# A retention, transformer and MLP kernel: three stages written in another order, a normalisation joined to the retention

## The chip, the cores and the metric

The kernel runs on one core of a Trainium2 chip. The metric is the time of one execution on the device in microseconds (us). Five engines work side by side, each with its own list of instructions: TensorE (PE in the profile, its weight loads PEld), VectorE (DVE), ScalarE (ACT), GpSimd (POOL) and SyncE (SP), which issues DMAs here. They wait for one another by semaphores.

## What is computed

x is 8 sequences of 512 tokens with 128 features. `_layernorm` takes mean and variance over the features, without weights.

```python
xn = _layernorm(x, axis=-1)
x = x + _L0_attn_ref(xn, ...) + _L0_ffn_ref(xn, ...)
xn = _layernorm(x, axis=-1)
x = x + _L1_attn_ref(xn, ...) + _L1_ffn_ref(xn, ...)
```

`_L0_attn_ref` is a retention with 16 heads of width 8: q, k and v are products of xn, k is normalised in each head, and a state decays by gamma and grows by v times k at each token:

```python
k = _layernorm(k)
S = gamma * S + v_t[..., :, None] * k_t[..., None, :]
y_t = jnp.einsum('bhde,bhe->bhd', S, q_t)
```

`_L0_ffn_ref` is a transformer of 6 layers with 16 heads of width 64, local attention over windows of 32 tokens, and a gated MLP behind a normalisation:

```python
for i in range(DEPTH):
    x = attn_layer(shift_tokens(x), Wqkv[i], q_scale[i], k_scale[i], Wo[i]) + x
    x = ffn_layer(shift_tokens(x), ln_g[i], ln_b[i], W1[i], b1[i], W2[i], b2[i]) + x
```

`_L1_attn_ref` is full attention with 16 heads, and `_L1_ffn_ref` an MLP whose weights are rounded to -1, 0 and 1, with a gelu and a normalisation over its 512 hidden features between the two products:

```python
h = jax.nn.gelu(jnp.einsum('btd,hd->bth', x, absmean(W_fc)), approximate=False)
h = layernorm(h, ln_w, ln_b)
return jnp.einsum('bth,dh->btd', h, absmean(W_proj))
```

## The kernel before

Features lie on the 128 partitions, tokens along the row; a sequence is one block of 512 columns, which is also the width of a PSUM bank (there are eight). `program` runs the stages one after another: load of x (2 MB), `layernorm_stage` "a", `retention_stage`, a store of the sum so far (`kept`), `transformer_stage`, a reload of `kept`, a second `layernorm_stage`, `softmax_stage`, `mlp_stage`. Each stage is a block in which every engine has its own list, and the next block begins when all are through.

`layernorm_stage` goes over the eight sequences in loops: mean by a product with `ones`, centring on VectorE, square on ScalarE, variance by a second product, root on ScalarE, reciprocal on VectorE.

`retention_stage` is written as a pipeline of passes u, four to a sequence (b, p = divmod(u, 4)). On TensorE a pass has `score(u)`, `weigh(u - 1)` and at one pass of each sequence a step for the next one: `rows` (k and v with tokens on the partitions, two items of 512 columns), `across`, `columns` (q or k with features on the partitions), `output`, `states` (the sums of each chunk of 64 tokens, in two banks). Two banks PG take all these items in turn; `order` lists them, and `emptied(pe, ...)` waits until the item two places earlier has been read. For `state` that reader is VectorE's `recur` (L450 and L453), seven operations that make the running states; for `rows` (L346) of the next sequence this is the wait on `state_done`. ScalarE's `copy_rows`, `square`, `copy_q`, `deviation` (a root, L507), `copy_k` and VectorE's `inverse`, `sum_squares`, `values` stand around them.

`transformer_stage` has 6 layers x 8 sequences x 4 tiles of 128 tokens = 192 tiles, one to a period t. In each period a hand-written list on every engine takes steps of several tiles: on TensorE `score(t)` (L1354 the mask, L1361 64 small products), `project(t + 2, i)` (L1319, three passes each: a product in high and low parts), `turn_max` (L1371), `weigh(t - 1)` (L1404, 64 small products), `shift`, `weights_across` (L1388, the transposed weights), `turn_result` (L1413), `project_v` (L1319), `turn_qk` (L1421, four turns), `output` (L1431, every other period). The MLP of a sequence j has its steps in one of four periods each; `job(t, behind)` gives the sequence whose tiles ended so many periods ago, or none: `mean` (L1438), `variance`, `hidden` (three pieces), `mlp_output`. What goes through a transposing product or a small sum uses two banks PT in turn; the list `turns` says which and in what order, and `emptied` waits for the copy of the turn two places earlier. ScalarE makes most of those copies (L1677 of `pt`, L1684 of the result, L1695 of q and k, L1663 of the maxima, `tr_mt`), in its own order; VectorE reads those of `mean` (L1584) and of the outputs.

`mlp_stage` first cuts the weights, then loops over the sequences for the hidden product (L1866) and gelu (L1935), and then loops over them for mean (L1874), centring (L1919), square (L1941), variance (L1880), root (L1944), reciprocal (L1921), scaling (L1925), affine (L1949) and product (L1886).

## Time and profile before

| what | value |
|---|---|
| median of 3 runs (lowest to highest) | 5069.25 us (5062.0 to 5087.86) |
| profiled execution | 5103.3 us, span 5101.5 |
| busy TensorE, weight loads | 4206.7 (82%), 2795.4 (55%) |
| busy VectorE, ScalarE, GpSimd | 2997.8 (59%), 2678.9 (53%), 2320.4 (45%) |
| granted TensorE clock, mean | 0.937 of full speed |
| load of x and first normalisation | 0 to 61.4 us |
| retention | 61.4 to 290.3 |
| transformer, first mask of tile 0 to last | 334.7 to 4199.1 |
| second normalisation, softmax stage | about 4254 to 4870 |
| last MLP | 4870 to 5101.5 |

The rows of one profiled execution stand below; its time lies 34 us above the median of the runs. Busy times of engines overlap. A row of a timeline that ends in [3.91 <-DVE x L453] says that the engine stood idle for 3.91 us and that VectorE's instruction of line 453 released it.

### The profile page before, as it was taken

What the parts mean: (1) busy time and instruction counts of PE and PEld (TensorE: products, weight loads), DVE (VectorE), ACT (ScalarE), POOL (GpSimd) and SP (SyncE); (2) the same over time, 40 slices, a digit from 0 to 9 for tenths busy, and PEclk for the clock granted to TensorE, in tenths of its full rate; (3) what the DMA queues carried; (4) which work ended last, traced back from release to release, by engine and by line L of the source; (5) the groups of instructions that cost most, each with busy time, mean ns of one, the idle gap of its engine ahead of it and who ended that gap; (6) DMA issues with size and microseconds to landing.
All of it is one profiled execution on the core that took longest, in us unless ns stands there. A gap on an engine that the chain in (4) does not pass through costs nothing. (4 is left out here: it accounts for less than half of the span.)

```text
span 5101.5 us, 160385 instructions
## 1 busy us (share of the span) xinstructions
PE 4206.7 (82%) x69250; PEld 2795.4 (55%) x69442; DVE 2997.8 (59%) x4429; ACT 2678.9 (53%) x4886; POOL 2320.4 (45%) x2090
## 2 busy tenths in 40 slices
PE   4868888888888888888888888888888884688866
PEld 2646666666666666666666666666666661222222
DVE  4446565666566666666656665666566554577624
ACT  4235555555555555555555555556555552466643
POOL 0245555555555555555555555555555541111000
PEclk6779999999999999999999999999999996699878
DMA  0022222222222222222222232222222221211000
GB/s 21 3 76 78 57 60 59 61 73 57 62 61 60 75 63 56 67 60 74 56 64 57 56 88 52 61 56 62 65 58 58 59 58 34 31 30 26 14 9 12
DMA packets 161947, 271.56 MB, mean 53 GB/s; under 512 B 40004, under 2 KB 49220, under 8 KB 159972
## 3 DMA queue, kind: packets, MB, share of 16 engines
q1 hardware_dynamic: 161256, 261.39, 20.3%
q8 instruction: 551, 9.03, 0.8%
q14 instruction: 140, 1.15, 0.1%
HBM read 23.96 MB, written 4.19 MB: 6 GB/s over the span
## 5 line engine op out<-in xcount | busy, mean ns | idle before, releaser
L1262 POOL TENSOR_TENSOR tr_qm<-tr_qm,tr_qn 128x1024 f32<-128x1024 f32 x384 | 912.7, 2377 | 816.1 <-DVE tr_qn L1536 816.1
L1651 ACT ACTIVATE tr_sqr<-ps 128x512 f32<-128x512 f32 x768 | 457.8, 596 | 1017.7 <-PE ps L1319 985.8
L1256 POOL TENSOR_TENSOR tr_qm<-tr_qm,tr_rn 128x1024 f32<-128x1024 f32 x384 | 722.7, 1903 | 15.0
L1553 DVE TENSOR_REDUCE tr_nmx<-ps 128x8 f32<-128x512 f32 x384 | 247.5, 686 | 699.8 <-PE ps L1361 678.1
L1533 DVE TENSOR_TENSOR tr_qm<-ps,tr_rope 128x512 f32<-128x512 f32 x768 | 527.3, 687 | 187.7 <-ACT tr_sqr L1651 180.2
L1319 PE MATMUL ps<-tr_whi,tr_xhi 128*128 128x512 f32 x1152 | 557.0, 484 | 48.1 <-POOL tr_wlo L1277 28.0
L1536 DVE TENSOR_TENSOR tr_qn<-ps,tr_rope 128x512 f32<-128x512 f32 x768 | 522.9, 681 | 0.0
L1421 PE MATMUL ps<-ident,tr_qm 128*128 128x128 f32 x3072 | 433.0, 281 | 71.3 <-ACT tr_kt L1695 58.4
L1319 PE MATMUL ps<-tr_wlo,tr_xhi 128*128 128x512 f32 x1152 | 470.4, 408 | 0.4 <-issue 0.3
L1319 PE MATMUL ps<-tr_whi,tr_xlo 128*128 128x512 f32 x1152 | 469.3, 407 | 0.0
L1544 DVE TENSOR_REDUCE tr_ss<-tr_sqr 128x16 f32<-128x1024 f32 x384 | 452.4, 1210 | 0.0
L1421 PEld LDWEIGHTS ps<-ident,tr_qm 128*128 128x128 f32 x3072 | 338.2, 141 | 198.6 <-ACT tr_kt L1695 104.2
L864 DVE TENSOR_REDUCE sm_nmax<-ps 128x1 f32<-128x512 f32 x512 | 320.5, 683 | 172.4 <-PE ps L788 172.4
L1431 PE MATMUL ps<-tr_ot,tr_wo 128*128 128x256 f32 x1536 | 357.2, 385 | 19.5 <-ACT tr_qt L1695 18.7
L921 ACT ACTIVATE sm_pt<-ps 128x512 f32<-128x512 f32 x512 | 275.8, 600 | 169.5 <-PE ps L799 169.1
L1670 ACT ACTIVATE tr_pw<-ps 128x1024 f32<-128x1024 f32 x192 | 197.2, 1027 | 318.6 <-PE ps L1379 318.6
L1404 PE MATMUL ps<-tr_v,tr_pt 64*32 64x64 f32 x24576 | 309.5, 225 | 63.5 <-issue 62.4
L1361 PE MATMUL ps<-tr_kt,tr_qt 64*32 64x64 f32 x24576 | 315.7, 225 | 42.3 <-issue 42.3
L1361 PEld LDWEIGHTS ps<-tr_kt,tr_qt 64*32 64x32 f32 x24576 | 277.3, 105 | 128.6 <-issue 125.2
L1404 PEld LDWEIGHTS ps<-tr_v,tr_pt 64*32 64x32 f32 x24576 | 263.2, 105 | 127.9 <-issue 115.1
L1319 PEld LDWEIGHTS ps<-tr_whi,tr_xhi 128*128 128x128 f32 x1152 | 223.8, 194 | 190.3 <-issue 128.9
L1431 PEld LDWEIGHTS ps<-tr_ot,tr_wo 128*128 128x128 f32 x1536 | 283.9, 190 | 77.1 <-ACT tr_qt L1695 41.4
(216 smaller groups left out, 7411.0 us busy)
## 6 DMA issues: line engine op xcount, KB each, us to landing
tr_v<-tr_tv SPq DMA_DIRECT2D x1152, 128.0 KB
tr_v<-tr_tv SPq DMA_DIRECT2D x672, 64.0 KB
tr_wraw<-in_tr_wqkv SPq DMA_DIRECT2D x6, 1536.0 KB, 6.6
tr_xs<-xa SPq DMA_DIRECT2D x48, 128.0 KB, 2.6
tr_xf<-xa SPq DMA_DIRECT2D x48, 128.0 KB, 2.6
tr_xs<-xa SPq DMA_DIRECT2D x48, 127.8 KB, 3.6
tr_xf<-xa SPq DMA_DIRECT2D x48, 127.8 KB, 3.6
sm_qs<-sm_hi SPq DMA_DIRECT2D x64, 64.0 KB
```

Source lines behind the costliest of these rows:

```text
L864: nc.vector.tensor_reduce(nmax[:, q % 2, r * TPS + i:r * TPS + i + 1], PM[n % RING], AX.X, ALU.max, negate=True).then_inc(max_done, 1)
L1256: nc.gpsimd.tensor_tensor(x, x, rn[:, n % 2, i, :].unsqueeze(2).broadcast_to([128, HEADS, DH]), ALU.mult).then_inc(scaled, 1)
L1262: nc.gpsimd.tensor_tensor(x, x, qn[:, 2 * i:2 * i + 2, :], ALU.add).then_inc(add_done, 1)
L1319: last = nc.tensor.matmul(out, x[:, par, tokens], wt[:, col:col + CH], start=(k == 0), stop=(k == 2))
L1361: last = nc.tensor.matmul(PS[e][wi * WIN:(wi + 1) * WIN, hp * 2 * WIN:(hp + 1) * 2 * WIN], qt[r, hp, wi * WIN:(wi + 1) * WIN], kt[r, hp, t ...
L1404: last = nc.tensor.matmul(PV[f][wi * WIN:(wi + 1) * WIN, cols], pt[r, e, i, wi * WIN:(wi + 1) * WIN], v2[r, n % 2, wi, cols], start=True, ...
L1421: last = nc.tensor.transpose(bank(("qk", n, i))[:, a * 128:(a + 1) * 128], qm[:, n % 2, i, a * 128:(a + 1) * 128], ident[:, :])
L1431: last = nc.tensor.matmul(bank(("wo", h))[:, 0:2 * TILE], wo[:, a, :], ot[:, a, :], start=(a == 0), stop=(a == PAIRS - 1))
L1533: nc.vector.tensor_tensor(heads(qm[:, n % 2, i, :]), heads(PK[i % 2]), cos.unsqueeze(1).broadcast_to([128, 8, DH]), ALU.mult)
L1536: nc.vector.tensor_tensor(qn[:, i, :].rearrange("p (h a d) -> p h a d", a=2, d=DH // 2), swapped, sin.rearrange("p (a d) -> p a d", a=2).u ...
L1544: nc.vector.tensor_reduce(ss[:, n % 2, i, :], sqr[:, 2 * i:2 * i + 2, :].rearrange("p a (h d) -> p (a h) d", d=DH), AX.X, ALU.add).then_in ...
L1651: nc.scalar.activation(sqr[:, i, :], PK[i % 2], ACT.Square).then_inc(sq_done, 1)
```

## The change

1. `layernorm_stage` "a" is gone. SP loads x by sequences in the retention's block, the first ahead of the constants. The retention's passes begin at -2 x PASSES, and the normalisation of sequence b + 2 is spread over the passes: `mean` and `variance` on TensorE (two more items on the PG banks), `center` and `correction` on VectorE, `square_x` and `inverse_deviation` on ScalarE (Ln and Exp in place of root and reciprocal, with a table load written by hand), `normalize` (one step of Newton and the scaling) on GpSimd. `rows` waits for it. SP stores each sequence of `kept` when its residual is added.
2. Two copies on ScalarE (`copy_states`) take the chunk sums out of their banks; `recur` reads the copy, and the next item on these banks waits for the copies.
3. In the transformer the steps have another order on every engine. `turn_result` comes a period later (t - 2) and ahead of `shift`; `weigh` stands behind all four projections; `turn_qk` stands among `hidden` and `project_v`; `mean` and `variance` stand at the end of the period; the MLP's steps come a period later, the output projection too.
4. `mlp_stage` is a pipeline of periods with three sequences in flight. The hidden product is made in two passes of high and low part of x; Ln and Exp and a step of Newton replace root and reciprocal; the weight `lnw` goes into `wp`, the bias `lnb` through `wp` into one column `shift`; the mean is taken from a sum of pairs that GpSimd makes; each sequence is stored when it is ready. `softmax_stage` is as it was.

The core of the diff:

```diff
-        LOADS = 16 * 11
+        LOADS = 16 * 12
-        for u in range(-PASSES, TOTAL + 2):
+        for u in range(-2 * PASSES, TOTAL + 2):
+            if p == 0 and is_seq(b + 2):
+                order.append(("mean", b + 2, 0))
+            if p == 1 and is_seq(b + 2):
+                order.append(("var", b + 2, 0))
...
             elif what == "state":
-                pe.wait_ge(state_done, (CHUNKS - 1) * (b + 1) - k)
+                pe.wait_ge(gain_read, 2 * b + k + 1)
...
+                load_x(0)
...
+                for b in range(1, SEQS):
+                    load_x(b)
+                for b in range(SEQS):
+                    sp.wait_ge(added, b + 1)
+                    sp.dma_start(kept[:, b * L:(b + 1) * L], xr(b)).then_inc(stored, 16)
...
+                def normalize(b):
+                    pool.wait_ge(var_read, b + 1)
+                    nc.gpsimd.tensor_tensor(cor[:, :], cor[:, :], rst[:, :], ALU.mult).then_inc(refined, 1)
...
+                    nc.gpsimd.tensor_scalar(cor[:, :], cor[:, :], -0.5, 1.5, ALU.mult, ALU.add).then_inc(refined, 1)
...
+                    nc.gpsimd.tensor_tensor(cor[:, :], cor[:, :], rst[:, :], ALU.mult).then_inc(refined, 1)
...
+                    nc.gpsimd.tensor_tensor(xn(b), xn(b), cor[:, :], ALU.mult).then_inc(normed, 1)
...
+                    if p == 2 and is_seq(b + 2):
+                        normalize(b + 2)
...
+                def mean(b):
+                    emptied(pe, "mean", b, 0)
+                    x_loaded(pe, b)
+                    nc.tensor.matmul(bank("mean", b, 0), ones[:, :], xr(b), start=True, stop=True).then_inc(item_done, 1)
...
                 def rows(b, k):
                     emptied(pe, "kv", b, k)
+                    if k == 0:
+                        pe.wait_ge(normed, b + 1)
...
-                        src = bank("state", b, n % 2)[:, n // 2 * 128:(n // 2 + 1) * 128]
+                        src = gain[:, n % 2, n // 2 * 128:(n // 2 + 1) * 128]
...
+                def inverse_deviation(b):
+                    act.wait_ge(item_done, use[("var", b, 0)] + 1)
+                    if b:
+                        act.wait_ge(normed, b)
+                    nc.scalar.activation(rst[:, :], bank("var", b, 0), ACT.Ln, bias=eps[:, 0:1]).then_inc(lnv_done, 1)
+                    act.wait_ge(lnv_done, b + 1)
+                    nc.scalar.activation(rst[:, :], rst[:, :], ACT.Exp, scale=-0.5).then_inc(rst_ready, 1)
+
+                def copy_states(b):
+                    act.wait_ge(item_done, use[("state", b, 1)] + 1)
+                    if b:
+                        act.wait_ge(state_done, (CHUNKS - 1) * b)
+                    for f, n in ((0, 4 * 128), (1, 3 * 128)):
+                        nc.scalar.activation(gain[:, f, 0:n], bank("state", b, f)[:, 0:n], ACT.Copy).then_inc(gain_read, 1)
...
-            return (t - 1) // 2 if is_tile(t - 1) and t % 2 == 0 else None
+            return (t - 2) // 2 if is_tile(t - 2) and t % 2 == 1 else None
...
+            if is_tile(t - 2):
+                turns += [("on", t - 2, 0), ("on", t - 2, 1)]
...
+                def hidden(i):
+                    pe.wait_ge(lo_ready, i + 1)
+                    for j in range(MT):
+                        if i:
+                            pe.wait_ge(gelu_done, MT * (i - 1) + j + 1)
+                        wj = wt[:, j * 128:(j + 1) * 128]
+                        nc.tensor.matmul(bank(j), wj, xhi[:, i % 2, :], start=True, stop=False)
+                        nc.tensor.matmul(bank(j), wj, xlo[:, i % 2, :], start=False, stop=True).then_inc(fc_done, 1)
...
+                for t in range(PERIODS):
+                    if t and is_seq(t):
+                        hidden(t)
+                    if is_seq(t - 1):
+                        mean(t - 1)
+                    if is_seq(t - 2):
+                        output(t - 2)
+                        variance(t - 2)
...
+                    if is_seq(t):
+                        gelu(t)
+                    if is_seq(t - 1):
+                        square(t - 1)
+                    if is_seq(t - 2):
+                        nc.scalar.preload_act_table_set("natural_log_exp_and_others")
+                        inverse(t - 2)
```

TensorE's order in a transformer period that has `mean`, from behind the projections to the next period's `score`, before (`tr_pw` are the weights, `tr_on` the result, `tr_qm` q and k, `tr_whi` and `tr_wlo` the parts of the weights):

```order
L1438 MATMUL ps<-tr_xf,ones 128x512
L1388 MATMUL ps<-ident,tr_pw 128x128 x8
L1413 MATMUL ps<-ident,tr_on 128x128 x8
L1319 MATMUL ps<-tr_whi,tr_xhi 128x512
L1319 MATMUL ps<-tr_whi,tr_xlo 128x512
L1319 MATMUL ps<-tr_wlo,tr_xhi 128x512
...
L1421 MATMUL ps<-ident,tr_qm 128x128 x16
L1354 MATMUL ps<-tr_mask,tr_identb 128x512 x2
L1361 MATMUL ps<-tr_kt,tr_qt 32x64 x64
```

and now, from `weigh` on (the line numbers are the changed kernel's: L1519 `weigh`, L1503 `weights_across`, L1536 `turn_qk`, L1434 `project_v`, L1558 `variance`, L1546 `output`, L1469 the mask):

```order
L1519 MATMUL ps<-tr_v,tr_pt 32x64 x64
L1503 MATMUL ps<-ident,tr_pw 128x128 x8
L1536 MATMUL ps<-ident,tr_qm 128x128 x8
L1434 MATMUL ps<-tr_whi,tr_xhi 128x512
L1434 MATMUL ps<-tr_whi,tr_xlo 128x512
L1434 MATMUL ps<-tr_wlo,tr_xhi 128x512
L1536 MATMUL ps<-ident,tr_qm 128x128 x8
...
L1558 MATMUL ps<-tr_xsq,ones 128x512
L1546 MATMUL ps<-tr_ot,tr_wo 128x256 x8
L1469 MATMUL ps<-tr_mask,tr_identb 128x512 x2
L1476 MATMUL ps<-tr_kt,tr_qt 32x64 x64
```

The turns of the result have left this stretch, the four turns of q and k are two and two with `project_v` between and behind them, `weigh` has come into it, and the mask stands behind `project_v` and what follows and no longer behind the turns.

ScalarE's order in the retention, one sequence of the steady loop, before (`ret_krs` is the root of `deviation`, `ret_kz` the copies of k):

```order
L496 ACTIVATE ret_kv<-ps 128x512
L533 ACTIVATE ret_y<-ps 128x4x64 x2
L496 ACTIVATE ret_kv<-ps 128x512
L503 ACTIVATE ret_ksq<-ret_kv 128x512
L515 ACTIVATE ret_q<-ps 128x512
L541 ACTIVATE ret_po<-ps 128x512
L507 ACTIVATE ret_krs<-ret_krs,eps 128x64
L523 ACTIVATE ret_kz<-ps,ret_pick 128x512 x4
```

and now (L614 the copies of the chunk sums, L599 `square_x`, L592 the root, L605 and L607 Ln and Exp, L679 the table load by hand):

```order
L614 ACTIVATE ret_gain<-ps 128x512
L614 ACTIVATE ret_gain<-ps 128x384
L581 ACTIVATE ret_kv<-ps 128x512
L639 ACTIVATE ret_y<-ps 128x4x64 x2
...
L588 ACTIVATE ret_ksq<-ret_kv 128x512
L599 ACTIVATE ret_xsq<-xa 128x512
...
L592 ACT_TABLE_LOAD
L592 ACTIVATE ret_krs<-ret_krs,eps 128x64
L679 ACT_TABLE_LOAD
L605 ACTIVATE ret_rst<-ps,eps 128x512
L607 ACTIVATE ret_rst<-ret_rst 128x512
L629 ACTIVATE ret_kz<-ps,ret_pick 128x512 x4
```

The copies of the chunk sums stand at the head, the square of the next sequence but one behind that of k, and two table loads with Ln and Exp between the root and the copies of k.

## Rows read from the trace of the kernel before

**Rows 1.** Windows by stage: span, busy PE, PEld, DVE, ACT, POOL, clock, DMA, GB/s

```profile
0.00:61.40 61.40, 17.36 (x32) 6.59 (x32) 36.39 (x27) 31.06 (x32) 0.21 (x4) 0.76 0.10 35
61.40:290.30 228.90, 170.76 (x4432) 129.54 (x4432) 98.72 (x186) 60.53 (x121) 45.87 (x32) 0.75 0.04 14
...
334.70:4199.10 3864.40, 3377.59 (x61599) 2418.28 (x61789) 2363.54 (x3447) 2134.11 (x3911) 2157.77 (x1967) 0.98 0.24 62
...
4870.00:5101.50 231.50, 141.95 (x259) 56.64 (x258) 80.19 (x93) 82.87 (x120) 0.00 (x0) 0.83 0.03 11
```

**Rows 2.** Waits of PE in the transformer: waiter, releaser, total us, times, longest

```profile
PE ps L1354 <- ACT tr_qt L1695: 96.4, 97, 1.0
PE ps L1388 <- DVE tr_xc L1584: 75.7, 47, 1.8
PE ps L1404 <- issue: 62.4, 78, 3.5
PE ps L1421 <- ACT tr_kt L1695: 58.4, 190, 0.3
PE ps L1361 <- issue: 42.3, 23, 2.4
PE ps L1413 <- ACT tr_pt L1677: 40.3, 142, 0.3
...
PE ps L1431 <- ACT tr_qt L1695: 18.7, 95, 0.2
```

**Rows 3.** Windows of two transformer periods of the same kind, columns as in rows 1

```profile
805.86:829.60 23.74, 20.73 (x332) 14.68 (x333) 11.85 (x18) 9.68 (x20) 11.87 (x14) 0.93 0.16 42
890.40:910.16 19.76, 18.91 (x332) 14.05 (x333) 11.85 (x18) 9.68 (x20) 11.88 (x14) 1.00 0.19 47
```

**Rows 4.** Timeline of retention: start us, us, engine, line, operation, [idle before <-releaser]

```profile
70.19 3.75 PE L346 MATMUL ps<-ret_wkv,xa 128*128 128x256 f32 x8 [40.45 <-DVE ret_wkv L462]
...
76.67 0.29 ACT L552 ACTIVATE ret_kdec<-ret_lng,ret_left 128x16 f32<-128x16 f32 x1
...
82.48 0.23 DVE L426 TENSOR_TENSOR ret_kg<-ret_krs,ret_kdec 128x64 f32<-128x64 f32 x1
...
188.44 2.27 DVE L453 SCALAR_TENSOR_TENSOR ret_state<-ret_state,ret_over,ps 128x128 f32<-128x128 f32 x6
...
190.76 2.07 PE L346 MATMUL ps<-ret_wkv,xa 128*128 128x256 f32 x4 [3.91 <-DVE ret_state L453]
...
196.64 1.08 PE L346 MATMUL ps<-ret_wkv,xa 128*128 128x256 f32 x4
...
201.60 1.27 POOL L254 TENSOR_TENSOR ret_qd<-ret_q,ret_qdec 128x512 f32<-128x512 f32 x1 [17.41 <-ACT ret_q L515]
...
202.84 2.07 POOL L272 TENSOR_TENSOR ret_held<-ret_state,ret_blocks 128x896 f32<-128x896 f32 x1
203.24 1.75 DVE L426 TENSOR_TENSOR ret_kg<-ret_krs,ret_kdec 128x64 f32<-128x64 f32 x1
```

**Rows 5.** The last MLP: ScalarE's timeline, and a piece of the chain

```profile
4891.51 1.28 ACT L1935 ACT_TABLE_LOAD   x1 [1.38 <-PE ps L1866]
4892.80 2.06 ACT L1935 ACTIVATE ml_hid<-ps 128x512 f32 x4
...
5077.20 3.45 PE ps L1874 x8
```

**Rows 6.** Timeline of one transformer period, engines mixed, columns as in rows 4

```profile
2009.07 0.30 PE L1371 MATMUL ps<-ident,tr_nmx 128*128 128x128 f32 x1
...
2009.72 0.25 ACT L1663 ACTIVATE tr_mt<-ps 32x128 fp32r<-32x128 f32 x1
...
2039.78 0.40 PE L1319 MATMUL ps<-tr_whi,tr_xhi 128*128 128x512 f32 x1
...
2040.01 0.40 PE L1319 MATMUL ps<-tr_whi,tr_xlo 128*128 128x512 f32 x1
...
2040.48 1.03 PE L1421 MATMUL ps<-ident,tr_qm 128*128 128x128 f32 x8
```

More of the change, by code:

```diff
@@ L32 @@
 LN_EPS = 1e-5
-FIRST = 1
 DEPTH = 6
@@ L1293, in _ @@
                 for t in range(FIRST_PERIOD, PERIODS):
+                    if job(t, 4) is not None:
+                        layer_norm(job(t, 4))
                     if is_tile(t + 1):
@@ new lines, in mean, with variance @@
+                def mean(i):
+                    pe.wait_ge(gsum_done, i + 1)
+                    if i:
+                        pe.wait_ge(centered, MT * i)
+                    for k in range(2):
+                        last = nc.tensor.matmul(bank(4), ones4[:, :], gs[:, i % 2, k, :], start=(k == 0), stop=(k == 1))
+                    last.then_inc(mean_done, 1)
+                def variance(i):
+                    pe.wait_ge(ssum_done, i + 1)
+                    if i:
+                        pe.wait_ge(cor_ready, i)
+                    for k in range(2):
+                        last = nc.tensor.matmul(bank(5), ones4[:, :], ss[:, k, :], start=(k == 0), stop=(k == 1))
+                    last.then_inc(var_done, 1)
@@ new lines, in output @@
+                def output(i):
+                    pe.wait_ge(centered, MT * (i + 1))
+                    if i >= 2:
+                        pe.wait_ge(scaled_out, i - 1)
+                    for j in range(MT):
+                        last = nc.tensor.matmul(bank(6 + i % 2), wp[:, j, :], g[:, i % 3, j, :],
+                                                start=(j == 0), stop=(j == MT - 1))
+                    last.then_inc(proj_done, 1)
+                pe.wait_ge(asum_done, 1)
+                nc.tensor.matmul(bank(5)[:, 0:2], ones4[:, :], asum[:, :], start=True, stop=True).then_inc(gamma_done, 1)
@@ new lines, in _ @@
+                pe.wait_ge(cut_ready, 1)
+                hidden(0)
+                pe.wait_ge(cut_ready, 2)
+                for j in range(MT):
+                    last = nc.tensor.matmul(bank(4)[:, 0:1], wp[:, j, :], lnb[:, j:j + 1], start=(j == 0),
+                                            stop=(j == MT - 1))
+                last.then_inc(shift_done, 1)
+                pe.wait_ge(scaled, 1)
+                for t in range(PERIODS):
+                    if t and is_seq(t):
[5 more added lines that the diff above has]
+                        variance(t - 2)
@@ new lines, in _ @@
+                dve.wait_ge(shift_done, 1)
+                link(nc.vector.tensor_copy(shift[:, :], bank(4)[:, 0:1]))
+                nc.vector.tensor_tensor(wp[:, :, :], wp[:, :, :], lnw[:, :].unsqueeze(2).broadcast_to([128, MT, 128]),
+                                        ALU.mult).then_inc(scaled, 1)
+                for t in range(PERIODS):
+                    if is_seq(t - 2):
+                        sum_squares(t - 2)
+                    if is_seq(t - 1):
+                        center(t - 1)
+                    if is_seq(t - 3):
+                        final(t - 3)
+                    if is_seq(t - 2):
+                        correction(t - 2)
```

517 lines of the change are left out of this document (306 added, 211 removed).

## The prediction

> **What bounds the kernel now.** First the table of windows by stage [rows 1]: normalisation with the load of x, 61.4 us; retention, 228.9; the transformer's 191 periods, 3864.4 (20.2 a period); the last MLP, 231.5. The reader should see that TensorE is busy for 3377.6 of the 3864.4 us in the transformer, so it is the bound there and its idle 487 us are all that a new order can win, while in the other three no engine reaches 75% of its window: they are bound by chains from engine to engine. Retention's clock of 0.75 is a mean of both levels (1.2 and 2.4 GHz).
>
> Then TensorE's waits inside the transformer [rows 2]. Five of them are waits for a copy out of a bank or for a step of another engine that ended too late: the mask of `score` for ScalarE's last copy of q and k (96.4), `weights_across` for VectorE's centring, which reads the bank that `mean` filled between the two turns (75.7), the turns of q and k for the copy before (58.4), the turn of the result (40.3), the output projection (18.7). Together 289.5. Two are waits for nothing that the profile shows: inside `weigh` (62.4 in 78 stalls) and inside `score` (42.3 in 23), the two bursts of 64 small products. What such a stall costs is in two periods of one kind [rows 3]: 23.74 us at a clock of 0.93 with one, 19.76 at 1.00 without, so 3.98 for a gap of at most 2.4, the longest in `score`.
>
> **Retention.** Before, its first products start at 70.19, behind the stage of normalisation [rows 4]. The decay tables end at 76.67 + 0.29 = 76.96, which is 15.6 us after the stage begins at 61.4. After, that stage begins at about 1 us and has two more loads ahead of the tables (1 us, estimate): tables at 17.6. ScalarE's square of sequence 0 stands behind them: 0.6, variance on TensorE at the slow clock 1.7, Ln and Exp 1.3, correction 0.75, and four operations on GpSimd at 1.27 or less, 4.4: products from 26.4, that is -43.8. Two for mean and variance of sequence 1 in the same start: **-42**. In the steady loop `rows` loses its wait of 3.91 for the last of VectorE's sums (2.27 for six), and the idle that slows the clock: four of its products take 2.07 behind the wait, 1.08 a little later. I count 3.91 and 2.0 (this and as much in the burst that follows, an estimate). New there: two fp32 products for mean and variance (0.86 each from 3.45 for four [rows 5]), 1.0 for two table loads with Ln and Exp, ahead of `copy_k` in ScalarE's order, and 0.5 because `rows` waits for GpSimd's normalised x and for ScalarE's two copies of the chunk sums. 5.9 - 1.7 - 1.0 - 0.5 = 2.7 for seven sequences: **-19**. Bounds: -40 (the loop gains nothing) to -75 (nothing is added but the two products). SP's store of each sequence is queued behind loads alone and nobody waits for it until the end. The four GpSimd operations go ahead of `residual`, and its `decayed_k` stays ahead of them.
>
> **A rule against it.** VectorE's product of `kg` takes 0.23 alone and 1.75 while GpSimd multiplies `held` for 2.07 [rows 4], so the two lock each other out. The Trainium skill ("SBUF — State Buffer", section "Who interferes with whom") says that a VectorE operation with two inputs in SBUF and a GpSimd operation that reads SBUF exclude one another. The trace agrees. By that rule the new sums and refinements on GpSimd in the MLP would hold VectorE's sum of squares for up to 2.4 us a sequence (estimate), and the total would be 4657 and not 4638 if that stood on the path, within the forecast's own range and part of its chance.
>
> **Transformer.** The order of TensorE changes, and with it which copy stands between two turns of the same bank. What goes: the result is turned a period later, behind `turn_max`, so nobody waits for a copy of a result that ScalarE has just begun (40.3 out); mean and variance stand at the period's end, where VectorE's and ScalarE's steps for them are a period old (75.7 out); hidden and `project_v` stand between the turns of q and k (58.4 out); `project_v` of three passes at 0.23 each (from 2039.78 to 2040.01 [rows 6]) stands behind the last turn, and in every kind of period something more (hidden, mean, variance or the projection), together longer than the 1.0 that the mask waits today, so its 96.4 goes, and the projection's 18.7 with it. What comes: the first turn of q and k waits for the copy of `pt` as the result's did, 0.3 [rows 2]: 0.30 x 192 = 57.6. The second turn of the result waits for `copy_max`: that copy starts at 2009.72 and ends at 2009.97, the turn of the maxima ends at 2009.37, and the first turn of the result fills 0.52 of it (1.03 for eight): 0.22 x 192 = 42. 289.5 - 57.6 - 42 = **-190**. Bounds: nothing (all of it comes back, below) and -289. ScalarE, VectorE and GpSimd keep their work. GpSimd now starts a period with `layer_norm`, ahead of its refinement for the next tile: it is busy for 11.9 of 19.76 us [rows 3] and the turns of q and k, which need the refinement, stand in the period's second half, so I cost that at nothing; without that cover the turns would wait for its length. VectorE's `final` now stands behind four turns of rotation and ScalarE's `affine` behind the copies of the weights; what needs them comes a period later, or (`gelu`) behind the next copy. SP has the same copies of v in the same place; its loads of the next weights move by one period of a layer's 32.
>
> The stalls: `weigh` stood 1.7 us behind the burst of `score` (six passes at 0.235 and the turned maxima, 0.30 [rows 6]); now the turned result (1.03), the shift and six more passes stand between as well, about 4.9. If the bursts run out of instructions because the second comes on top of the first, the stalls in `weigh` go; those of `score` stay. I take 55 of 62.4 and nothing for the clock: **-55**. Bounds: 0, and 104.7 x 3.98 / 2.4 = -174, which has the slower clock in it.
>
> **MLP.** Before, one sequence after another goes through product, centring, square, variance, root, reciprocal, scaling, affine and product. After, three are in flight. Per sequence ScalarE has the cut of x 0.6, a table load 1.28, four gelu 2.06 [rows 5], a square as long, another load 1.28, Ln and Exp 1.3: 8.6. TensorE has eight passes at 0.235 [rows 6], 1.9, and eight fp32 products at 0.86, 6.9: 8.8. GpSimd has 1.27, about 2.4 for a sum twice as wide, and 3.2 of refinement: 6.9. I take 10 a sequence, since each hands to the next by semaphores and GpSimd locks VectorE out: 14 before the loop (loads and the cutting of weights, as now), 7 x 10, and 22 for the last chain: 106, against 231.5: **-125**. Bounds: -95 (14 a sequence) and -140 (8).
>
> A table load takes 1.28 and the next operation starts 1.29 after the load's start [rows 5]. The Trainium skill ("ScalarE: Activation LUTs", section "What ACT_TABLE_LOAD costs") adds about 1.38 us of drain to each switch; the row shows none. By it the loads in retention and the MLP (30 in all, of which half stand on the path, estimate) would cost some 20 us more: 4660, again within the forecast's own range.
>
> **The sum.** -42 - 19 - 190 - 55 - 125 = -431. The profiled execution took 5103.3 us (span 5101.5), so 4672 in such an execution; the median, 5069.25, is 34 lower: 4638, called **4640**. The bad ends of all terms but the 190, which is (A), add 21 + 55 + 30 = 106, and the good ends of all but the stalls, which are (B), take off 14 + 99 + 15 = 128: the forecast's own range is 4510 to 4745.
>
> **The rivals.**
> (A) *The waits come back at the two banks.* ScalarE copies in order, and the new order puts `pt`, `qk`, the gates and the values on two banks in turn. Any copy that is late by as much as today's 0.3 at each of three or four more turns in a period gives back 190: 4830. For it: 524 waits for ScalarE's copies, of at most 1.0 us, stand in [rows 2] today, so its copies are just in time or just late everywhere. Against: ScalarE is busy for 9.68 of 19.76 us [rows 3]. Chance 0.12.
> (B) *All stalls go,* with the clock they cost: -174 and not -55: 4519. For it: the stall comes with a clock below 1.00 in [rows 3]. Against: `score` still issues its 64 products behind a mask as before. Chance 0.10.
> (C) *Slower: the supply of instructions becomes the bound.* The bursts stand elsewhere in the program and each stall costs 3.98 us. The change loses its 431 us from 108 more stalls on, somewhat over one in two periods; one in each of 192 periods gives 4638 + 764 = 5400. For it: 101 stalls in 384 bursts exist today and nothing in the profile tells what sets them. Against: the number of instructions per period does not change and the two bursts lie further apart. Chance 0.03.
> (D) *The copied chunk sums free nothing:* `rows` waits for ScalarE as long as for VectorE, 3.91 as now [rows 4]. Then the -19 becomes +22 by what is added (3.2 for seven): 4680, within the forecast's own range and part of its chance. For it: ScalarE has only one place in its order for them. Against: two copies take about 1.1 (estimate from four gelu in 2.06 [rows 5]) and six of the seven sums 2.27.
> Something between (A) and no change at all (one stage pays and the others do not, 4840 to 5094) has 0.04.
>
> **How the numbers follow.** The forecast has 0.71. The range 4500 to 4840 takes in (A) and (B) and leaves out (C), the case in between and the tails of the forecast. A measurement of this kernel tells about 0.5% (25 us) from no change. Faster by more than that: the forecast, (A), (B) and half of the case in between, 0.95; within: its other half, 0.02; slower: (C), 0.03.
>
> **What will show it.** In the windows: retention's first product at about 26 us and its stage about 61 us shorter in all with the normalisation; a mean period of about 18.9 us; the MLP in about 106. In the waits: the five groups of [rows 2] gone, the first turn of q and k at about 58 and the second of the result at about 42, the stalls in `weigh` below 10. I am wrong in mechanism if a wait for a copy in the transformer exceeds 100 us, if the stalls are more than before, or if `rows` in retention still waits 3 us a sequence.

## The result and the profile after

The changed kernel takes 4518.04 us in the median of 4 runs (4509.24 to 4525.85), before 5078.56 on the same chip: a ratio of 0.8897, 95% interval 0.886 to 0.8933, or 560 us less. The forecast was 4640, 431 less. The time lies in the range, at the low end of the forecast's own (4510 to 4745) and next to the 4519 of rival (B); whether for (B)'s reason is told below.

Both profiles are cut here at SP's first DMA of each block: normalisation with retention, transformer, second normalisation with softmax stage, last MLP. The columns are those of [rows 1]. Before:

```profile
0.00:290.30 290.30, 188.12 (x4464) 136.13 (x4464) 135.11 (x213) 91.59 (x153) 46.07 (x36) 0.75 0.05 18
290.30:4254.34 3964.04, 3430.80 (x62112) 2446.97 (x62304) 2393.30 (x3495) 2165.99 (x3956) 2186.12 (x1988) 0.97 0.24 62
4254.34:4871.59 617.25, 446.07 (x2416) 155.68 (x2416) 389.97 (x629) 338.48 (x657) 88.19 (x66) 0.83 0.16 27
4871.59:5101.50 229.91, 141.70 (x258) 56.64 (x258) 79.44 (x92) 82.87 (x120) 0.00 (x0) 0.83 0.03 12
```

and after, with the 191 periods of the transformer alone in the last row:

```profile
0.00:211.09 211.09, 160.89 (x4464) 116.77 (x4464) 110.69 (x205) 103.32 (x176) 81.54 (x68) 0.94 0.08 25
211.09:3788.41 3577.32, 3357.85 (x62304) 2391.35 (x62304) 2396.05 (x3495) 2183.46 (x3956) 2182.24 (x1988) 0.99 0.27 69
3788.41:4409.57 621.16, 452.00 (x2416) 157.55 (x2416) 389.99 (x629) 338.69 (x657) 88.22 (x66) 0.82 0.16 27
4409.57:4513.50 103.93, 78.75 (x202) 40.46 (x202) 55.43 (x77) 65.11 (x78) 63.24 (x40) 0.86 0.07 26
253.80:3723.90 3470.10, 3296.23 (x61765) 2356.09 (x61765) 2364.69 (x3445) 2148.98 (x3907) 2150.64 (x1964) 1.00 0.27 69
```

| stage | before | after | change | forecast |
|---|---|---|---|---|
| normalisation and retention | 290.3 | 211.1 | -79 | -61 |
| transformer | 3964.0 | 3577.3 | -387 | -245 |
| second normalisation, softmax stage | 617.3 | 621.2 | +4 | 0 |
| last MLP | 229.9 | 103.9 | -126 | -125 |

The four changes add up to 588 and not to 560, as the profiled execution before (5103.3) lies 25 us above the median of its runs.

The last row of the fence against the third of [rows 1] is the same 191 periods: 3864.4 became 3470.1. TensorE's idle fell by 312.9 (486.8 to 173.9), and its busy time by 81.4 with the same instructions, which is the clock: 0.98 to 1.00 (the counts of instructions differ, as some records of products are missing from each trace).

TensorE's waits in these periods (total us, times, longest), to be held against [rows 2]; L1536 is `turn_qk`, L1567 `hidden`, L1476 `score`, L1519 `weigh`, L1528 `turn_result`, L1469 the mask:

```profile
PE ps L1536 <- ACT tr_pt L1793: 47.5, 190, 0.3
PE ps L1567 <- ACT tr_kt L1811: 28.6, 46, 0.6
PE ps L1476 <- issue: 28.5, 32, 1.8
PE ps L1519 <- issue: 18.6, 13, 3.2
PE ps L1528 <- ACT tr_mt L1779: 17.1, 87, 0.3
PE ps L1536 <- DVE tr_hb L1715: 7.4, 46, 0.2
...
PE ps L1469 <- ACT tr_qt L1811: 0.7, 4, 0.2
```

The five groups of 289.5 are gone; the mask's 96.4 is 0.7. All waits for another engine together were 351.8 and are 109.2; all that end in "issue" were 127.1 and are 54.6.

In the retention (timeline, columns as in [rows 4]) the first products start at 28 us, `rows` (L409) waits for GpSimd's normalised x (L322), and the copy of the chunk sums (L614) has been done for 1.25 us by then:

```profile
27.98 3.75 PE L409 MATMUL ps<-ret_wkv,xa 128*128 128x256 f32 x8 [7.16 <-POOL xa L322]
...
108.68 0.98 ACT L614 ACTIVATE ret_gain<-ps 128x512 f32<-128x512 f32 x2 [1.26 <-PE ps L425]
...
110.91 1.10 PE L409 MATMUL ps<-ret_wkv,xa 128*128 128x256 f32 x4 [1.17 <-POOL xa L322]
...
131.31 1.10 PE L409 MATMUL ps<-ret_wkv,xa 128*128 128x256 f32 x4 [1.18 <-POOL xa L322]
```

From 110.91 to 131.31 a sequence takes 20.4 us, and its products 1.10 for four, where [rows 4] has 2.07.

### The profile page after: what moved, and what is told of

Read it like the earlier page. It is cut to its first block and busy times, and to the rows that moved or that the text cites. A ratio compares the mean times of both kernels' runs of the same rounds, so it can differ in the third digit from the quotient of the medians.

```text
span 4513.5 us, 159955 instructions
## 1 busy us (share of the span) xinstructions
PE 4049.5 (90%) x69386; PEld 2706.1 (60%) x69386; DVE 2952.2 (65%) x4406; ACT 2690.6 (60%) x4867; POOL 2415.2 (54%) x2162
## 3 DMA queue, kind: packets, MB, share of 16 engines
q8 instruction: 552, 9.04, 0.9%
## 5 line engine op out<-in xcount | busy, mean ns | idle before, releaser
L1434 PE MATMUL ps<-tr_whi,tr_xhi 128*128 128x512 f32 x1152 | 561.0, 487 | 34.4 <-POOL tr_wlo L1392 23.1
L1536 PE MATMUL ps<-ident,tr_qm 128*128 128x128 f32 x3072 | 431.5, 281 | 55.8 <-ACT tr_pt L1793 47.5
L1662 DVE TENSOR_REDUCE tr_ss<-tr_sqr 128x16 f32<-128x1024 f32 x384 | 463.5, 1207 | 0.0
L1793 ACT ACTIVATE tr_pt<-ps 128x512 f32<-128x512 f32 x384 | 209.1, 595 | 421.5 <-PE ps L1503 421.5
L1434 PE MATMUL ps<-tr_wlo,tr_xhi 128*128 128x512 f32 x1152 | 458.7, 398 | 0.9 <-issue 0.9
L1434 PE MATMUL ps<-tr_whi,tr_xlo 128*128 128x512 f32 x1152 | 458.7, 398 | 0.0
L1536 PEld LDWEIGHTS ps<-ident,tr_qm 128*128 128x128 f32 x3072 | 340.0, 141 | 156.4 <-ACT tr_pt L1793 94.6
L1546 PE MATMUL ps<-tr_ot,tr_wo 128*128 128x256 f32 x1536 | 347.3, 379 | 0.0
L1476 PEld LDWEIGHTS ps<-tr_kt,tr_qt 64*32 64x32 f32 x24576 | 274.9, 105 | 119.4 <-issue 115.9
L1476 PE MATMUL ps<-tr_kt,tr_qt 64*32 64x64 f32 x24576 | 315.0, 225 | 29.9 <-issue 29.7
L1546 PEld LDWEIGHTS ps<-tr_ot,tr_wo 128*128 128x128 f32 x1536 | 291.9, 190 | 62.4 <-issue 12.0
L1519 PEld LDWEIGHTS ps<-tr_v,tr_pt 64*32 64x32 f32 x24576 | 259.0, 105 | 109.2 <-issue 108.7
L1434 PEld LDWEIGHTS ps<-tr_whi,tr_xhi 128*128 128x128 f32 x1152 | 218.2, 189 | 166.9 <-issue 125.1
L1567 PE MATMUL ps<-tr_xc,tr_w 128*128 128x512 f32 (+1 forms) x576 | 280.6, 610 | 38.9 <-ACT tr_kt L1811 28.6
```

Of the source, the lines that this page charges most:

```text
L1434: last = nc.tensor.matmul(out, x[:, par, tokens], wt[:, col:col + CH], start=(k == 0), stop=(k == 2))
L1476: last = nc.tensor.matmul(PS[e][wi * WIN:(wi + 1) * WIN, hp * 2 * WIN:(hp + 1) * 2 * WIN], qt[r, hp, wi * WIN:(wi + 1) * WIN], kt[r, hp, t ...
L1536: last = nc.tensor.transpose(bank(("qk", n, i))[:, a * 128:(a + 1) * 128], qm[:, n % 2, i, a * 128:(a + 1) * 128], ident[:, :])
L1546: last = nc.tensor.matmul(bank(("wo", h))[:, 0:2 * TILE], wo[:, a, :], ot[:, a, :], start=(a == 0), stop=(a == PAIRS - 1))
L1567: nc.tensor.matmul(bank((kind, j, i))[0:HW[i], :], w1[:, at:at + HW[i]], xc[:, :], start=True, stop=True).then_inc(turn_done, 1)
L1662: nc.vector.tensor_reduce(ss[:, n % 2, i, :], sqr[:, 2 * i:2 * i + 2, :].rearrange("p a (h d) -> p (a h) d", d=DH), AX.X, ALU.add).then_in ...
```

## The experiments

The transformer before took 3964 us in one profile and 3935 in two others with its code untouched, since the stalls and the clock differ from one execution to the next; a verdict on that stage needs more than that.

**The three parts alone.** Each is the kernel before with one part taken from the change.

```diff
-            layernorm_stage(nc, ps, sem, "a", plain(xr), plain(xa), ones, eps)
-            retention_stage(nc, ps, sem, w, plain(xa), plain(xr), eps)
+            retention_stage(nc, ps, sem, w, plain(xa), plain(xr), kept, ones, eps, ident)
```

> The kernel before with the normalisation joined to the retention alone, transformer and MLP as before. Theory: 79 us shorter, about 5000. Rival (only the start of the stage pays, the steady loop gives its wait back to GpSimd's normalisation): 42 to 47 us shorter, about 5035.

Measured: ratio 0.9805 (0.9764 to 0.9846), 99 us less than the before of its chip. The stage itself ended at 213.3; over the nine runs that have it unchanged, the whole change (211.1) among them, it ended between 205.1 and 215.9. The transformer, unchanged, took 3935 in this profile. The interval takes in the expected 79 at its edge and leaves out the 42 to 47 of the rival, so the theory stands.

For the transformer alone, `transformer_stage` of the change:

```diff
-        FIRST_PERIOD, PERIODS = -5, NT + 5
+        FIRST_PERIOD, PERIODS = -5, NT + 6
...
+            if is_tile(t - 2):
+                turns += [("on", t - 2, 0), ("on", t - 2, 1)]
```

> The kernel before with the transformer's stage of the changed kernel alone. Theory (the stage's gain is its own: waits, stalls and the clock that they cost): 387 us shorter, 5078.6 - 387 = about 4690, with the transformer's idle in the two bursts near 50 us and its clock at 1.00. Rival (the stalls depend on where the instructions of the whole program lie, so part of the gain came by luck of place): idle in the bursts near 100 and clock 0.98 as before, gain only 245, about 4835.

Measured: 4718.83, ratio 0.9266 (0.9224 to 0.9308), 376 less than the 5095 of its chip; the stage took 3572.9. The idle in the two bursts is 38.7 and the clock 1.00. The gain is the stage's own; luck of place is out.

For the MLP alone, `mlp_stage` of the change:

```diff
-                with pe.Fori(0, SEQS) as i:
+                for t in range(PERIODS):
+                    if t and is_seq(t):
+                        hidden(t)
```

> The kernel before with the last MLP as a pipeline alone. Theory: 126 us shorter, about 4953, with 9 us a sequence. Rival (the chip's clock at the end depends on what ran before, and the MLP pays less alone): under 110 us shorter, above 4968.

Measured: ratio 0.974 (0.9701 to 0.978), 136 less; the stage took 104.7. The product of the three ratios is 0.885, the whole change 0.8897: the parts add up.

**Where `weigh` stands.** The first run puts one step of TensorE back:

```diff
                     if is_tile(t):
                         turn_max(t)
+                    if is_tile(t - 1):
+                        weigh(t - 1)
                     if is_tile(t - 2):
                         turn_result(t - 2, 0)
...
                     if job(t, 5) is not None:
                         mlp_output(job(t, 5))
-                    if is_tile(t - 1):
-                        weigh(t - 1)
```

> The changed kernel with one step of TensorE put back: weigh(t - 1) directly behind turn_max, 1.7 us behind the burst of score as before, ahead of the turned result. Theory (two bursts close together run out of instructions): idle inside weigh goes from 19 back to about 60 us, some 20 periods fall to a clock of 0.93, and although the turn's wait for copy_max (17) is covered, the time rises to 4570 to 4620. Rival (the stalls left weigh for another reason): idle in weigh stays under 25, and the time is 4500 to 4525.

Measured: 4745.13, ratio 0.9303 (0.9263 to 0.9344); the transformer took 3807.1, 230 more. The largest wait of the kernel is now

```profile
PE ps L1519 <- issue: 120.8, 103, 2.9
```

and TensorE is busy for 3457.8 in the stage in place of 3357.9, which is the clock. The theory's direction stands, its size does not: the idle in `weigh` is twice the 60 that were expected, and the loss of 227 by the medians is far more than the 52 to 102. So the second run gives `weigh` its old neighbours behind it as well:

```diff
+                    if is_tile(t - 1):
+                        weigh(t - 1)
                     if is_tile(t):
                         shift(t)
                     if is_tile(t + 2):
                         project(t + 2, 2)
                         project(t + 2, 3)
+                    if is_tile(t - 2):
+                        turn_result(t - 2, 0)
+                        turn_result(t - 2, 1)
```

> The changed kernel with weigh directly behind turn_max as before the change, 1.7 us behind the burst of score, and with the shift and two projections between it and the turned result, which stands behind them (ScalarE's copies of the result behind its exponentials). It tells the two gaps of the last run apart. Theory A (the gap ahead of weigh decides): idle in weigh 55 to 70 us as before the change, the clock at 0.93 in some 20 periods, 4590 to 4640. Theory B (the cost in the last run came of three dense groups in a row, so the gap behind weigh counts as much): idle in weigh 30 to 55 and 4540 to 4590. Rival (neither): 4500 to 4540.

Measured: 4766.76, ratio 0.9367 (0.9339 to 0.9395), no better and above the ranges of both theories, and

```profile
PE ps L1519 <- issue: 122.9, 110, 3.2
```

With its old neighbours back behind it `weigh` stalls as much, so B falls. A had the right gap but the wrong count: before the change only two kinds of period in four had the gap of 1.7 us. Counted over the timeline of the 191 periods before, `weigh` stalled 32 and 34 times in the two kinds with nothing between but projections and maxima, 9 times in the kind with `variance` between and 3 times in the kind with `mlp_output`. In this second run no such step stands there in any period, and the four kinds in the same order have 34, 30, 20 and 25. That explains how many stalls there are, and not how long they last: in the first two kinds there are as many as before (64 for 66), and they last 88 us together where they lasted 50. Why is not shown. The third run leaves `weigh` there and adds slow work ahead of it, and the fourth has the same work with `weigh` where the change put it:

```diff
+                    if i < 2:
+                        passes(PK[i % 2], n, i, (1 - i // 2) * INNER + i % 2 * CH)
                     passes(PK[i % 2], n, i, (1 - i // 2) * INNER + i % 2 * CH).then_inc(qk_done, 1)
```

> The kernel with weigh directly behind turn_max (4745 us, 0.930 of before) with the first two projections made twice into the same bank, the second time over the first: 6 passes of 0.235, 1.4 us a period of slow work between the burst of score and weigh (1.7 becomes 3.1), 269 us more of product in all. Theory (instructions run out where two bursts stand close): the stalls in weigh fall from 103 to under 30, their 120 us and some 100 of slower clock come back, and the time is 4790 to 4850. Rival (the time between the bursts does not matter, only what stands in which place): 4745 + 269 = about 5010.

> The changed kernel, with weigh where the change put it, and the first two projections made twice as in the other run of this set: the price of the added passes alone. Both theories: 4518 + 269 = about 4790, less what the added passes cover of waits for ScalarE and of the 49 us of stalls (up to 60): 4730 to 4790.

Measured: 4762.56, ratio 0.9331 (0.9304 to 0.9358), and 4759.87, ratio 0.9326 (0.9299 to 0.9353), with `weigh` at L1521:

```profile
PE ps L1521 <- issue: 47.0, 43, 2.0
```

```profile
PE ps L1521 <- issue: 9.0, 12, 1.2
```

With the projections doubled the place of `weigh` costs nothing that the two times show (16 us between the stages of the two profiles); without them it costs 230. Or: six more passes in every period cost 242 us where `weigh` stands late and 17 where it stands early, by the medians of different chips (218 and 14 by the ratios). The periods of the third run are no longer than those of the first, 19.46 us against 19.35, so it is not more time in a period that took the stalls away. This decides for the work between the two bursts. The expectation was off all the same: the time lies below its 4790 to 4850, and the 43 stalls that are left are more than the "under 30". Nor is that work all: after the change 10 of the 13 stalls in `weigh` stand in the one kind of period that ends with `mean`, at a gap of 5.3 us, and two other kinds have 1 and 2 at the same gap.

What one stall looks like and what it costs is in the timeline of TensorE before, in a period without a step between (the burst of `score` ends, six passes, the maxima, `weigh`):

```profile
622.87 0.39 PE L1319 MATMUL ps<-tr_wlo,tr_xhi 128*128 128x512 f32 x1
623.15 0.30 PE L1371 MATMUL ps<-ident,tr_nmx 128*128 128x128 f32 x1
623.38 1.42 PE L1404 MATMUL ps<-tr_v,tr_pt 64*32 64x64 f32 x121
626.84 0.31 PE L1404 MATMUL ps<-tr_v,tr_pt 64*32 64x64 f32 x7 [2.05 <-issue]
...
628.55 0.40 PE L1319 MATMUL ps<-tr_whi,tr_xhi 128*128 128x512 f32 x1
628.78 0.45 PE L1319 MATMUL ps<-tr_whi,tr_xlo 128*128 128x512 f32 x1
629.03 0.63 PE L1319 MATMUL ps<-tr_wlo,tr_xhi 128*128 128x512 f32 x1
```

After 121 of the 128 records of `weigh` (the trace has two for each of its 64 products) nothing runs for 2.05 us, and some 2 us later a pass takes 0.63 in place of 0.40: the clock has fallen to its lower level. Before, 40 of the 191 periods had a granted clock below 0.985, and in all but two a single pause of 1.5 us or more stood in them; eight of these pauses were no stalls but the wait of `weights_across` for VectorE's centring (1.8). Not every such pause costs the clock: it fell beside 37 of the 77 pauses of over 1.5 us, and beside 29 waits for the centring it did not. After, 5 periods are left.

What a stall waits for stands in the trace too. The queue of instructions (q8) moves packets of 16 KB, and the trace has the start and the end of each. In the window 624.20:624.30, just before the stall above, one is under way:

```profile
q8 instruction: 1, 0.02, 69.2%
```

It starts at 624.22 and is in at 625.32, and TensorE goes on 1.52 later, at 626.84. So it is with every stall: each of the 101 in `weigh` and `score` before ends 1.17 to 1.61 us after the end of a packet of its own, each of the 47 in the whole stage after the change 1.20 to 1.57, and each of the 130 with `weigh` put back 1.19 to 1.63. A moment taken at random lies so in about 7 of 100 cases. From the start of that packet to the next product it is 2.2 to 3.3 us. The bursts do run out of instructions. By an estimate from the counts (141692 records of products and weight loads over 551 packets, some 257 to a packet) a burst, 128 records with as many loads in 1.5 us, uses up a packet in less time than one takes to come.

**What stands between the turns of q and k.** First all four turns go back to the end of the period, in the list of turns and on ScalarE too:

```diff
-                    if is_tile(t + 1):
-                        turn_qk(t + 1, 0)
-                        turn_qk(t + 1, 1)
...
+                    if is_tile(t + 1):
+                        for i in range(4):
+                            turn_qk(t + 1, i)
                     if half(t) is not None:
                         output(half(t))
```

> The changed kernel with the four turns of q and k together at the end of the period again, behind project_v, mean and variance (list of turns, TensorE and ScalarE alike). Theory (what stands between the turns is what took their waits away): the turns wait 0.3 each period again (58), the mask waits up to 1.0 in the periods without an output projection (96), and the wait of the first turn for the copy of pt (47) goes: 80 to 125 us more than the 4518 of the changed kernel, 4600 to 4645. Rival (the waits went because ScalarE's whole order is earlier now): under 30 us more, below 4550.

Measured: 4938.71, ratio 0.9704 (0.9676 to 0.9732), 421 more than the change where 80 to 125 were expected. The waits (L1534 `turn_qk`, L1467 the mask, L1565 `hidden`, L1474 `score`):

```profile
PE ps L1534 <- DVE tr_cor L1704: 82.3, 46, 1.8
PE ps L1467 <- ACT tr_qt L1807: 76.3, 98, 0.8
PE ps L1565 <- ACT tr_xc L1850: 75.7, 48, 7.8
PE ps L1534 <- DVE tr_xc L1698: 64.5, 47, 1.7
PE ps L1474 <- issue: 62.6, 35, 2.4
PE ps L1534 <- ACT tr_kt L1807: 54.2, 191, 0.3
```

The mask (76) and the turns (54) came back as expected. What the expectation left out are 147 us for VectorE: `mean` and `variance` now stand on the two banks just ahead of turns that need them, as `mean` stood ahead of `weights_across` before the change. `hidden` waits 75.7 for ScalarE in place of 9.5, `score` stalls for 62.6 in place of 29.7, and TensorE is busy for 3389 us in the 191 periods in place of 3296, which is the clock. That `mean` and `variance` are the last turns of a period is as much of the gain as what stands between the turns; the rival falls.

Then `project_v` one place earlier, for the 47.5 that the change left:

```diff
                     if is_tile(t + 1):
+                        project_v(t + 1, 0)
                         turn_qk(t + 1, 0)
                         turn_qk(t + 1, 1)
...
-                        project_v(t + 1, 0)
+                        project_v(t + 1, 1)
                         turn_qk(t + 1, 2)
```

> The changed kernel with each half of project_v one place earlier: the first ahead of the first two turns of q and k, the second ahead of the last two, ScalarE's copies to match. Theory (the 47 us that the first turn of q and k waits for the copy of pt are uncovered time on TensorE): 47 us less, about 4470. Rival (the wait moves: project_v waits for the banks of the rotation, or the mask of score for the last turn): within 15 us of 4518.

Measured: 4558.43, ratio 0.8952 (0.8925 to 0.8979), no better than the change; the stage took 3622.5 in place of 3577.3.

```profile
PE ps L1476 <- issue: 43.9, 32, 2.3
PE ps L1567 <- ACT tr_kt L1810: 42.9, 46, 1.1
PE ps L1528 <- ACT tr_mt L1778: 24.4, 124, 0.3
...
PE ps L1546 <- ACT tr_qt L1810: 14.5, 48, 0.3
PE ps L1553 <- ACT tr_qt L1810: 14.1, 47, 0.3
```

The wait for `pt` is gone, and the last turn of q and k has lost the cover behind it: `output` and `mean` wait for its copy (L1546 and L1553), `hidden` and `score` lose more. The rival's reason stands, and the loss of 40 is more than its 15.

Last, ScalarE's `affine` ahead of the copies of the weights:

```diff
+                    if job(t, 4) is not None:
+                        affine(job(t, 4))
                     if is_tile(t):
                         copy_weights(t, 0)
                         copy_weights(t, 1)
-                    if job(t, 4) is not None:
-                        affine(job(t, 4))
```

> The changed kernel with ScalarE's affine one place earlier, ahead of the copies of the weights. Theory (hidden waits 28.6 us in 46 periods for a copy of q and k that stands behind affine, and ScalarE is idle ahead of the copies of the weights): that wait falls to under 15 and the time by 15 to 30 us, 4490 to 4505. Rival (the copies of the weights now wait for affine, so the wait moves to the turns of q and k): within 10 us of 4518.

Measured: 4506.98, ratio 0.8838 (0.8808 to 0.8868). The wait of `hidden` fell from 28.6 to

```profile
PE ps L1567 <- ACT tr_kt L1811: 12.7, 44, 0.3
```

and the stage from 3577.3 to 3561.7, as the theory has it. The time lies between the ranges of the theory (4490 to 4505) and the rival (4508 to 4528), on another chip. It is the fastest kernel of this study; its interval still touches the change's, so the gain in time is not shown.

**The retention.** Without the copies of the chunk sums:

```diff
-                pe.wait_ge(gain_read, 2 * b + k + 1)
+                pe.wait_ge(state_done, (CHUNKS - 1) * (b + 1) - k)
...
-                        src = gain[:, n % 2, n // 2 * 128:(n // 2 + 1) * 128]
+                        src = bank("state", b, n % 2)[:, n // 2 * 128:(n // 2 + 1) * 128]
```

> The changed kernel without the copies of the chunk sums: recur reads the banks, and the next item on them waits for its seven operations. Theory (the copies free the banks about 2.8 us earlier than VectorE's last sum, which then waits behind the decay of the scores): the retention takes 228 in place of 211 us, in all about 4538, and rows waits for VectorE 3 to 4 us a sequence. Rival (D of the prediction: rows waits for GpSimd's normalised x and for ScalarE anyway, so the copies free nothing): retention within 5 us of 211, in all 4515 to 4523.

Measured: 4568.86, ratio 0.8947 (0.892 to 0.8975). The retention ends at 255.8 and not at 211:

```profile
98.12 2.07 PE L409 MATMUL ps<-ret_wkv,xa 128*128 128x256 f32 x4 [3.91 <-DVE ret_state L521]
105.02 2.02 PE L409 MATMUL ps<-ret_wkv,xa 128*128 128x256 f32 x4
...
125.59 2.07 PE L409 MATMUL ps<-ret_wkv,xa 128*128 128x256 f32 x4 [3.91 <-DVE ret_state L521]
```

The wait is the old 3.91, and a sequence takes 27.47 (98.12 to 125.59) in place of 20.40. Of the 7.07 only 2.73 are wait (3.91 less 1.18); the rest is the clock, 0.83 in this stage against 0.94: TensorE is busy for 22.44 of the 27.47 and for 18.11 of the 20.40, with 558 records of products in both. The expectation had the wait and not the clock, so its 228 for the end of the stage was 28 too early. Rival (D) of the prediction is out.

Then one table load for the whole stage, k's root by Ln and Exp, on top of `project_v` earlier:

```diff
-                    nc.scalar.activation(krs[:, :, :], krs[:, :, :], ACT.Sqrt, scale=1.0 / DK,
+                    nc.scalar.activation(krs[:, :, :], krs[:, :, :], ACT.Ln, scale=1.0 / DK,
                                          bias=eps[:, 0:1]).then_inc(kstd_done, 1)
+                    act.wait_ge(kstd_done, b + 1)
+                    nc.scalar.activation(krs[:, :, :], krs[:, :, :], ACT.Exp, scale=-0.5).then_inc(krs_done, 1)
```

> The changed kernel with project_v earlier as in the other run of this set, and in the retention the root of k's deviation by Ln and Exp as well, so that one table load at the start serves the whole stage (17 loads less there, and VectorE's reciprocal). Theory (the two loads a sequence stand in the chain to GpSimd's normalisation, for which rows waits 1.0 to 1.2 us a sequence): the retention is 10 to 15 us shorter, in all about 4455. Rival (GpSimd's four operations alone set that wait): the retention is under 5 us shorter, about 4470.

Measured: 4564.59, ratio 0.8959 (0.8923 to 0.8994), the same as `project_v` earlier alone; the retention ended at 207.5, and at 205.1 there. In time the rival stands, but not its reason. Where the clock held, a sequence is shorter without the loads, 19.77 for 20.40, and where it fell, longer; two in a row:

```profile
102.78:122.55 19.77, 18.56 (x558) 13.66 (x559) 13.81 (x23) 9.41 (x18) 10.16 (x9) 0.99 0.05 17
122.55:143.76 21.21, 20.01 (x558) 14.67 (x559) 13.96 (x25) 9.41 (x18) 10.15 (x9) 0.93 0.05 17
```

So the loads did hold the chain by some 0.6 a sequence, and the clock took it back; why it fell here is not shown.

## Why the prediction was right, and where not

- **MLP: right.** -126 measured, -125 forecast; 9 us a sequence and not 10, and the start 15.7 and not 14. The lock between VectorE and GpSimd is there but the other way round than taken: VectorE's sum of squares, begun first, keeps its 1.21 us, and GpSimd's product beside it takes 2.18 where it takes 1.27 alone.

```profile
4444.98 1.21 DVE L2104 TENSOR_TENSOR ml_ss<-ml_sq 128x1024 f32<-128x1024 f32 x1
4445.14 2.18 POOL L2015 TENSOR_TENSOR ml_cor<-ml_cor,ml_rst 128x512 f32<-128x512 f32 x1 [4.22 <-DVE ml_cor L2110]
...
4448.12 1.27 POOL L2019 TENSOR_TENSOR ml_cor<-ml_cor,ml_rst 128x512 f32<-128x512 f32 x1
```

  The Trainium skill ("SBUF — State Buffer", section "Who interferes with whom") has this too: the one that issues first holds the pair. The trace agrees, and the 4657 worked out from that section is out.
- **A table load costs its row.** In the MLP after, a load begins at 4441.63 and takes 1.28, and the next operation begins at 4442.93. The 4660 by the drain is out.

```profile
4441.63 1.28 ACT L2192 ACT_TABLE_LOAD   x1
...
4442.93 0.69 ACT L2179 ACTIVATE ml_rst<-ps,eps 128x512 f32<-128x512 f32 x1
```

- **Retention: the start right, the loop too small.** First products at 28.0, for 26.4 and the 2 beside it: 42.2 less, for 42. They wait for the chain that was forecast, decay tables (18.2 for 17.6), square, variance, GpSimd's four operations. The loop and its end gave 37 and not 19. `rows` waits 1.18 where 0.5 was put. The term that was mis-sized is the clock, put at 2.0 a sequence: taking the copies out again costs 4.3 a sequence in clock. The end of the stage is 4.5 shorter too, since the store of 2 MB is done by then; that was not counted. One bound was added up wrong: with nothing added but the two products the loop gains 4.2 in each of seven sequences, so the good end is -71 and not -75.
- **Waits in the transformer: the mechanism right, the size off.** The five groups went and the two forecast waits came: 47.5 for 57.6 at the first turn of q and k, 17.1 for 42 at the turn of the result. The 42 was a slip: by the figures that stand beside it the copy ends 0.60 after the turn of the maxima and the first turn fills 0.52 of that, which leaves 0.08 and not 0.22, or 15 us; 87 of 190 tiles met it, by 0.2. The waits of `hidden` and of the turns beside it, which I left as they were, fell from 59 to 36. Net -243 and not -190.
- **The stalls: the place right, the sum wrong.** Stalls in `weigh` fell from 62.4 to 18.6 (below 10 was forecast), those in `score` from 42.3 to 28.5, all together by 72 and not 55. The step that failed is "nothing for the clock": 81 us of slower clock went with the stalls and with the waits of 1.8 for the centring. That one term is over half of the 142 by which the transformer beat the forecast. Some of both is the execution that was profiled: in the two other profiles of the untouched transformer (3935 us) TensorE is busy for 3361 us in the 191 periods and not for 3378, so 65 of the 81 and 113 of the 142 are left.
- **The rivals.** (A), (C) and (D) did not happen. (B) named the measured time, and half of its reason: stalls and clock together gave 154 of its 174, but the stalls did not all go, 54.6 us that end in "issue" are left, and the waits made up the rest. That the time still lies in the range is in part luck: in the profiles the change is worth 588 and not 431, all the large misses go the same way, and the range had its room there for rival (B). (C)'s mechanism is real, though: with `weigh` put back the kernel loses 230 of its gain to it, and the change would have been 4745.

What stays open: what sets the moment at which a packet of instructions starts, and how many are held ahead. The queue (q8 on the profile's page) moved 9.04 MB in 552 packets after, and 9.03 MB in 551 before, so the supply as a whole is the same, and only its place against the bursts differs. Nor was it tried to put slow work ahead of `score` in the periods that begin without an output projection ahead of them, where all its 32 stalls after the change stand (before, 22 of 23).

## What to carry to other kernels

Price a pause on TensorE with the clock that it may cost, whatever the pause waits for: here a stall of 2.2 us cost 4.0 where the clock fell with it, which it did beside about half of the pauses of over 1.5 us, and in the retention the clock was worth more than the wait itself. Spread dense bursts of small products apart with slow products, since an order in which every step is covered can still run out of instructions. And a cover that is moved uncovers the place that it came from: count what stands behind every turn of a bank, not only behind the one that waits.

## What was not expected of the hardware

- Six passes (1.4 us of work) added between two bursts in each of 192 periods, 269 us of product by the sum, cost 17 us where the bursts stood close, and 242 where they stood apart.
- Every one of the 101 stalls in the bursts before ends 1.17 to 1.61 us after a packet of instructions is in: the supply of instructions bounds TensorE there, with 16 KB a packet and 2.2 to 3.3 us from its start to the next product.
- Stalls depend on the work between the bursts in steps: 18 to 34 stalls in 48 periods at a gap of 1.7 to 1.9 us, 9 with one more fp32 product between, 3 with the three products of `mlp_output`.
- The same order of the retention runs at 0.94 of the clock with a wait of 1.18 a sequence and at 0.83 with one of 3.91.
